# Two scatter streams, norm blocks interleaved with products, edge masks in memory of their own, masks loaded ahead of weights

### What does this kernel compute?

```python
edge_index = jnp.stack([src, dst])
h = jnp.maximum(_layernorm(x, axis=-1), 0.0)
x = x + L0(h, edge_index)      # scores K[src].Q[dst], exp, sum by dst, V; h + attention, batch norm
h = jnp.maximum(_layernorm(x, axis=-1), 0.0)
# L1 = conv(relu(conv(h))), conv(h) = mean_by_dst(h[src]) @ Wl.T + h @ Wr.T + b
x = x + L1(h, edge_index)
h = jnp.maximum(_layernorm(x, axis=-1), 0.0)
# L2 = gelu(batch_norm(sum_by_dst(dinv[src] * dinv[dst] * (h @ W.T)[src]) + b)) + h
x = x + L2(h, edge_index)
h = jnp.maximum(_layernorm(x, axis=-1), 0.0)
# L3: logits = q[src] . k[dst] * scale + edge_attr; softmax over the edges of src; sum of att * v[dst]; @ Wo + bo
x = x + L3(h, edge_index, edge_attr_8)
```

### What does the change do?

The scatters form two streams, tiles 0 to 84 and tiles 85 to 169, each serial in itself; all 170 stand ahead of layer 1's work in GpSimd's program. If edges lie outside their bands, the streams wait for each other. In ln1 the first pass of the first gather group is issued block by block behind each turn; in ln2 and ln3 the product with W and the v product are issued block by block, two blocks behind the turns, and VectorE stores them. Produced blocks then have two PSUM banks in place of four, and turned blocks two. The product with W is stored in hn in place of vn, and its splits come after all ten blocks. The edge masks are made in two buffers that b2 doesn't share. In layer 3's attention, the mask is loaded ahead of the table rows, and the store of the output block and the reload of x ahead of both.

```diff
@@ -192,8 +192,13 @@
                     nc.vector.bn_aggr(mv[0:B, i, :], st[0:B, i, :]).then_inc(aggr, 1)
                     if i >= 1:
                         inverse(i - 1, 1)
+                    if follow and i >= ahead + 3:
+                        follow(dve, i - ahead - 3)
                 inverse(NB - 1, 0)
                 inverse(NB - 1, 1)
+                if follow:
+                    for i in range(NB - ahead - 3, NB):
+                        follow(dve, i)
             def scalar(act):
                 def norm(i):
@@ -217,7 +222,7 @@
                 for i in range(NB - ahead - 1, NB):
                     store(i)
-            def tensor(pe):
+            def tensor(pe, follow=None, beside=None):
                 def turn(i):
                     pe.wait_ge(done, past + i + 1)
                     if i >= banks:
@@ -226,11 +231,16 @@
                         last = nc.tensor.transpose(ps[:, bank0 + i % banks, k * B:(k + 1) * B],
                                                    hout[:, i, k * 128:(k + 1) * 128], ident[0:B, 0:B])
                     last.then_inc(turned, 1)
-                for i in range(NB + ahead):
+                for i in range(NB + ahead + 2):
                     if i < NB and produce:
                         produce(pe, i)
-                    if i >= ahead:
+                    if ahead <= i < NB + ahead:
                         turn(i - ahead)
+                        if beside:
+                            beside(pe, i - ahead)
+                    if follow and i >= ahead + 2:
+                        pe.wait_ge(stored, past + i - ahead - 1)
+                        follow(pe, i - ahead - 2)
             return vector, scalar, tensor, (done, past), (stored, past + NB)
...
@@ -452,11 +462,19 @@
             ready, done = sem(name + "_ready"), sem(name + "_stored")
             groups = [range(u, u + 4) for u in range(0, len(MC), 4)]
-            def pe_(pe, many, packed=None):
+            def block_of_first_pass(pe, i):
+                for u in groups[0]:
+                    m, c0, cn = MC[u]
+                    nc.tensor.matmul(ps[:, u % 8, 0:cn], upper(source[:, i, m * 128:(m + 1) * 128]),
+                                     upper(counts[:, i, c0:c0 + cn]), start=(i == 0), stop=False)
+
+            def pe_(pe, many, packed=None, begun=False):
                 def run(count_parts):
                     for g, group in enumerate(groups):
                         passes = [(part, cpart) for part in range(3) for cpart in count_parts]
                         for n, (part, cpart) in enumerate(passes):
+                            if begun and g == 0 and n == 0:
+                                continue
                             if g == 0 and part and cpart is upper:
                                 pe.wait_ge(parts_ready[part - 1], NB)
                             for u in group:
...
@@ -640,19 +658,20 @@
                 qkv0[1](act, only=u)
-        s_scat = sem("weights_scattered")
-
-        def scatter(pool, first, last):
-
-            for t in range(first, last):
-                if t == 0:
-                    pool.wait_ge(s_fill, 16 * FILL_DMAS)
-                    pool.wait_ge(s_wsum, BATCHES)
-                    pool.wait_ge(e0, 4)
-                else:
-                    pool.wait_ge(s_scat, 16 * t)
+        s_scat = [sem(f"weights_scattered{j}") for j in range(2)]
+        STREAM = TILES // 2
+
+        def scatter(pool, in_bands):
+
+            for n in range(TILES):
+                k, stream = divmod(n, 2)
+                t = stream * STREAM + k
+                if k:
+                    pool.wait_ge(s_scat[stream], 16 * k)
+                if not in_bands and n:
+                    pool.wait_ge(s_scat[1 - stream], 16 * (k + stream))
                 pool.indirect_dma_start(table, bass.IndirectOffsetOnAxis(ap=widx[:, t:t + 1], axis=0), wsum[:, t, :],
-                                        None, compute_op=ALU.add).then_inc(s_scat, 16)
+                                        None, compute_op=ALU.add).then_inc(s_scat[stream], 16)
         SRC_SLOTS, DST_SLOTS = 10, 16
         onehot_src = view(Mem.w, SRC_SLOTS, FOLD // 2, p=B).bitcast(BF16)
...
-        EARLY_SCATTERS = 90
-
         def count_gpsimd(pool):
-            scatter(pool, 0, EARLY_SCATTERS)
+            pool.wait_ge(s_outside, 5)
+            found = pool.value_load(outside)
+            pool.wait_ge(s_fill, 16 * FILL_DMAS)
+            pool.wait_ge(s_wsum, BATCHES)
+            pool.wait_ge(e0, 4)
+            with pool.If(found < 1):
+                scatter(pool, True)
+            with pool.Else():
+                scatter(pool, False)
         def make_onehots(dve):
...
@@ -1162,16 +1192,15 @@
             pool.wait_ge(*h1_turned)
             for i in range(NB):
                 nc.gpsimd.tensor_tensor(xn[:, i, :], xn[:, i, :], b2B, ALU.add).then_inc(s_b2add, 1)
-            scatter(pool, EARLY_SCATTERS, TILES)
         def sage1_tensor(pe):
             pe.wait_ge(s_bn0a, 1)
             pe.wait_ge(s_bn0d, KT - 1)
-            ln1_pe(pe)
+            ln1_pe(pe, beside=g1[4])
             pe.wait_ge(s_x1, NB)
             pe.wait_ge(*h1_turned)
             found = pe.value_load(many[0:1, :], min_val=0, max_val=EDGES)
-            g1[0](pe, found, s_pack)
+            g1[0](pe, found, s_pack, begun=True)
             pe.wait_ge(s_rc, 2)
             pe.wait_ge(g1[3], 8)
...
         z1 = products("z1", turned_units((w[0], aT), (w[1], hT)), store_relu, "a")
         edge_masks = nc.dram_tensor("edge_masks", (N, N), BF16, kind="Internal").ap()
-        made_masks = [view(Mem.turned + j * N // 2, N // 2, p=B).bitcast(BF16) for j in range(3)]
-        s_mmade, s_msaved = sem("mask_made"), [sem(f"mask_saved{j}") for j in range(3)]
+        made_masks = [view(Mem.turned + j * N // 2, N // 2, p=B).bitcast(BF16) for j in range(2)]
+        s_mmade, s_msaved = sem("mask_made"), [sem(f"mask_saved{j}") for j in range(2)]
         def z1_sync(sp):
             for i in range(NB):
                 sp.wait_ge(s_mmade, i + 1)
-                sp.dma_start(edge_masks[i * B:(i + 1) * B, :], made_masks[i % 3]).then_inc(s_msaved[i % 3], 16)
-            for j in range(3):
-                sp.wait_ge(s_msaved[j], 16 * len(range(j, NB, 3)))
+                sp.dma_start(edge_masks[i * B:(i + 1) * B, :], made_masks[i % 2]).then_inc(s_msaved[i % 2], 16)
+            for q in s_msaved:
+                sp.wait_ge(q, 16 * NB // 2)
         def z1_vector(dve):
             dve.wait_ge(s_fill, 16 * FILL_DMAS)
-            dve.wait_ge(s_b2add, NB)
             for i in range(NB):
-                if i >= 3:
-                    dve.wait_ge(s_msaved[i % 3], 16 * (i // 3))
-                nc.vector.tensor_scalar(made_masks[i % 3], counts[:, i, :], 0.0, EMPTY, ALU.is_le, ALU.mult).then_inc(s_mmade, 1)
+                if i >= 2:
+                    dve.wait_ge(s_msaved[i % 2], 16 * (i // 2))
+                nc.vector.tensor_scalar(made_masks[i % 2], counts[:, i, :], 0.0, EMPTY, ALU.is_le, ALU.mult).then_inc(s_mmade, 1)
...
@@ -1285,42 +1313,34 @@
         x2_units = natural_units((w[2], aT), (w[0], vT))
         def produce_x2(pe, i):
-            if i >= 4:
-                pe.wait_ge(s_x2, i - 3)
+            if i >= 2:
+                pe.wait_ge(s_x2, i - 1)
             for j, (left, right) in enumerate(x2_units[i]):
-                last = nc.tensor.matmul(ps[0:B, i % 4, :], left, right, start=(j == 0), stop=(j == len(x2_units[i]) - 1))
+                last = nc.tensor.matmul(ps[0:B, i % 2, :], left, right, start=(j == 0), stop=(j == len(x2_units[i]) - 1))
             last.then_inc(s_x2p, 1)
         ln2_v, ln2_s, ln2_pe, _, h2_turned = norm_and_turn(
-            "ln2", xn, hn, add_bank(s_x2p, s_x2, xn, xn), produce_x2, ahead=2)
+            "ln2", xn, hn, add_bank(s_x2p, s_x2, xn, xn, banks=2), produce_x2, ahead=2, turn_banks=(2, 2))
         def store_scaled(e, u, bank):
-            if e == "a":
-                return nc.scalar.activation(vn[:, u, :], bank, ACT.Copy, scale=dinv[:, u:u + 1])
-            return nc.vector.tensor_scalar(vn[:, u, :], bank, dinv[:, u:u + 1], None, ALU.mult)
-
-        rest3 = [hn[:, i, :] for i in range(NB)]
-        sp3 = split("xw", vn, rest3)
-        xw = products("xw", natural_units((w[1], hT)), store_scaled, "ad", banks=4)
+            return nc.vector.tensor_scalar(hn[:, u, :], bank, dinv[:, u:u + 1], None, ALU.mult)
+
+        rest3 = [vn[:, i, :] for i in range(NB)]
+        sp3 = split("xw", hn, rest3)
+        xw = products("xw", natural_units((w[1], hT)), store_scaled, "d", banks=4, first_bank=4)
         def x2_tensor(pe):
             pe.wait_ge(s_wl[2], 16)
             pe.wait_ge(s_wr2, 16)
+            pe.wait_ge(s_w2, 16)
             pe.wait_ge(g2[3], 12)
-            ln2_pe(pe)
-            pe.wait_ge(s_w2, 16)
-            pe.wait_ge(s_x2, NB)
-            pe.wait_ge(*h2_turned)
-            xw[0](pe)
```

(86 more changed lines are left out.)

### What did one profiled run look like?

The page is one execution under the profiler, slowest core; times in us unless marked ns, Lnnn a source line. Parts: engine busy times, 40 slices in busy tenths (PEclk is TensorE's granted clock), DMA queues, the critical chain, the costliest instruction groups (busy, mean ns, idle before and its releaser), DMA issues. The chain is left out here.

```text
span 1422.0 us, 19818 instructions
## 1 busy us (share of the span) xinstructions
PE 1306.8 (92%) x8064; PEld 732.4 (52%) x8064; DVE 851.2 (60%) x1417; ACT 518.2 (36%) x882; POOL 536.5 (38%) x244
## 2 busy tenths in 40 slices
PE   5999979999999679998999999959998999999998
PEld 3656753332323255554444444545445777767775
DVE  6898867878787794003412243371117878888885
ACT  5117863434344340011001211161015656665664
POOL 0000000455555455563455553545204444444443
PEclk9999999999999979999999999979999999999999
DMA  7579999211100311102211113111708687787740
GB/s 209 193 236 328 328 333 323 41 3 2 2 3 2 87 14 2 3 2 89 61 3 2 2 2 105 3 3 2 189 33 203 135 183 170 178 183 175 176 106 23
DMA packets 103925, 147.07 MB, mean 103 GB/s; under 512 B 72985, under 2 KB 73615, under 8 KB 101297
## 3 DMA queue, kind: packets, MB, share of 16 engines
q1 hardware_dynamic: 32911, 144.35, 36.9%
q0 software_dynamic: 70720, 1.06, 5.0%
q10 hardware_dynamic: 195, 0.27, 0.1%
HBM read 86.24 MB, written 59.05 MB: 102 GB/s over the span
## 5 line engine op out<-in xcount | busy, mean ns | idle before, releaser
L654 POOL DMA_INDIRECT edge_weights<-mem x170 | 362.4, 2132 | 616.9 <-DMA edge_weights<-mem 616.7
L400 PE MATMUL ps<-mem 128*128 128x417 f32 (+2 forms) x816 | 319.5, 551 | 7.8 <-ACT mem L1437 2.6
L1562 POOL TENSOR_TENSOR mem<-mem 125x1250 f32<-125x1250 f32 x40 | 148.7, 3718 | 253.0 <-ACT mem L1654 253.0
L400 PEld LDWEIGHTS ps<-mem 128*128 128x128 f32 (+1 forms) x816 | 157.1, 194 | 156.7 <-issue 150.3
L469 PE MATMUL ps<-mem 125*128 125x417 bf16 (+1 forms) x1080 | 206.5, 353 | 7.0 <-ACT mem L206 2.1
L469 PEld LDWEIGHTS ps<-mem 125*128 125x128 bf16 x1080 | 105.8, 98 | 107.7 <-issue 12.8
L1654 ACT ACTIVATE mem<-mem 125x1250 f32<-125x1250 f32 x80 | 108.2, 1353 | 127.9 <-DVE mem L1698 127.8
L1698 DVE CUSTOM_DVE_ANT_0 mem<-ps,mem 125x1251 f32<-125x1251 f32 x80 | 113.6, 1458 | 40.8 <-PE ps L1574 33.6
L999 ACT ACTIVATE mem<-ps 125x834 f32<-125x834 f32 (+1 forms) x120 | 98.4, 862 | 100.5 <-PE ps L894 100.5
L1053 DVE TENSOR_TENSOR mem<-mem 125x834 f32<-125x834 f32 (+1 forms) x120 | 123.3, 1028 | 4.1
L894 PE MATMUL ps<-mem 64*125 64x417 f32 (+1 forms) x480 | 104.2, 546 | 11.4 <-issue 6.8
(11 more groups left out here) (161 smaller groups left out, 1295.8 us busy)
## 6 DMA issues: line engine op xcount, KB each, us to landing
edge_weights<-mem SPq DMA_DIRECT2D x12, 4072.0 KB, 44.2
mem<-edge_weights SPq DMA_DIRECT2D x10, 4375.0 KB
mem<-edge_keys_row SPq DMA_DIRECT2D x10, 1062.5 KB, 5.6
mem<-edge_weights SPq DMA_DIRECT2D x10, 507.8 KB
mem<-in_x SPq DMA_DIRECT2D x10, 448.0 KB
edge_masks<-mem SPq DMA_DIRECT2D x10, 305.2 KB
mem<-edge_masks SPq DMA_DIRECT2D x10, 273.4 KB
edge_weights<-mem POOLq DMA_INDIRECT x170, 3.6
```

Of the source, the lines that this page charges most:

```text
L400: last = nc.tensor.matmul(bank(u)[:, 0:right.shape[-1]], left, right, start=(j == 0), stop=(j == len(pairs) - 1))
L654: pool.indirect_dma_start(table, bass.IndirectOffsetOnAxis(ap=widx[:, t:t + 1], axis=0), wsum[:, t, :], None, compute_op=ALU.add).then_inc ...
L1562: nc.gpsimd.tensor_tensor(p, p, weights[i % 2][:, :, 2 * pr + 1], ALU.mult).then_inc(s_wp, 1)
```

### How fast was the old version?

| what | value |
|---|---|
| median time of 3 runs | 1427.82 us |
| profiled execution | 1423.87 us |
| its span | 1422.0 us |
| mean granted TensorE clock | 0.974 of full speed |
| TensorE matmul (PE) busy | 1306.8 us, 92% |
| VectorE (DVE) busy | 851.2 us, 60% |
| ScalarE (ACT) busy | 518.2 us, 36% |
| GpSimd (POOL) busy | 536.5 us, 38% |
| mean DMA rate | 103 GB/s |

### What did the forecast say?

The prediction took TensorE, busy for 1306.8 of 1422.0 us, to bound the kernel. Its terms, 11 (ln1) + 6 (ln3) + 3 (ln2) + 6 (clock) + 8 (waits) = 34 us, gave 1394 us, between 1374 and 1414 us.

### What happened to the run time?

Run time went down by 3.1%.

The kernel after takes 1381.76 us (median of 4 runs, 1379.56 to 1386.02), against 1427.37 us for the kernel before, timed beside it: a ratio of 0.9686 (95% interval 0.9659 to 0.9713), 3.1% faster. The profiled spans are 1422.0 and 1379.3 us, 42.7 us apart.

A forecast was written before the change was run, and what follows sets the result against it.

The forecast's parts named there:

- The scatters taken as a small wait: Layer 3's bias-weight scatters: two in about 3.6 us, about 360 us in all; TensorE felt only some 3 us of the first wait.
- ln1, mis-sized: In ln1, 40 matmuls of the first gather group, 353 ns each or 14 us, move into 18 us idle: 11 us off.
- ln2 and ln3: ln2 idles only at its end, 3 us; in ln3 the 22 us v product moves into 11 us of idle time, 6 us.
- The clock: In filled stretches of the norms the clock stays up, so work at 0.75 and 0.80 and what follows gets some 6 us faster.
- The attention: Layer 3's attention: masks ahead of table rows remove most of the late mask and part of 8.2 us waiting; together 8 us.
- The other side: Nonstop scatters slow VectorE in layer 0's attention, b2 additions reach ln2 late: 40 us lost, 1434 us; chance of slower 0.07.

### Why was the prediction right, and where it was not?

**The main cause.** The change is worth 45.6 us, and most of it hangs on the scatters of layer 3's bias weights. In one serial stream they were a second path, almost as long as TensorE's own. Behind their end, at about 994 us, SyncE issued the first table rows (4.9 MB), and behind those the save of x; and q, the last product ahead of layer 3's scores, goes into x's memory, so it can't be stored before x is saved. In the four traces of kernels with one stream, q's first store stands between 1040.9 and 1049.0 us, whatever TensorE had gained ahead of it. With the three interleaved norms alone the kernel took 1432.53 us against 1432.32 us: TensorE came earlier to q and waited there for 18.3 us, and the first scores came at 1075.2 us, against 1075.0 us in a kernel without interleaving on the same chip. With everything but the second stream (80 of the 170 scatters again behind b2's additions) it took 1420.65 us, hardly less than the 1421.07 us of the attention's new order of loads alone, and TensorE waited 27.5 us at q. Two streams end the scatters at about 692 us; q's first store moved to 1004.2 us, and the wait for the saved x is gone.

The parts then add up step by step, on two chips on which the kernel before takes the same 1432.3 and 1432.5 us: with the new order of loads in the attention 1421.07 us, with two streams and the masks' own memory besides 1395.27 us, with the interleaving besides 1383.35 us. That is 11.3, 25.8 and 11.9 us. The two streams weren't run alone: by the starts of TensorE's instructions, 15.5 of the 25.8 us lie in the turn back and the second gather, where the masks' own memory works, and 8.7 us in the stage that ends with q. Without the second stream the first part is lost in the wait at q.

**Direction and size.** The forecast was 34 us faster, 1394 us in a range from 1374 to 1414 us; the time is 1381.76 us. Direction and range held, but the terms were off in both directions and partly made up for each other: that the sum came within 12 us is in part luck.

**The scatters taken as a small wait.** The prediction said that TensorE felt only some 3 us of the wait for the saved x, and took no more than that for the scatters. For the kernel before that reading is right: 2.6 us in its trace. The step that failed is that I read the price of the chain from the wait that it caused before, and not how far the rest could move ahead of it. The sign was ScalarE's 49.6 us of waiting for the saved x: it ended at 1040.9 us, by the scatters and the loads behind them, so what TensorE gains ahead of it is lost there. The prediction added up its terms as if each paid by itself; with one stream, the interleaving paid nothing.

**A term that the sum left out.** The prediction didn't mention the edge masks' own memory. Before, the buffers of the masks held b2, a bias of layer 1, until GpSimd had added it, behind 90 scatters, so VectorE made the masks late and came late to copying the turned blocks of z1, layer 1's inner result, which TensorE turns back and which are then split for the second gather. With memory of their own the masks are made earlier. In the traces the turn back and split fell from 10.6 to 5.5 us, and the second gather from 71.7 to 67.9 us, as its first 10 us no longer ran at a granted clock of 0.71, between the two levels of 1.2 and 2.4 GHz, after TensorE's idle gap. Together 8.8 us, and more where the scatters are slower: TensorE's wait for those copies was 3.9 us in the trace of before and 10.4 and 13.8 us in two kernels on a second chip that still shared the memory; in those that didn't it is gone. With one stream this gain, too, ends in the wait at q.

**ln1, mis-sized.** The prediction took 11 us for moving 40 matmuls of the first gather into the idle time of ln1, the norm ahead of it; undoing it costs 3.9 us. Two errors stand behind that. First, 40 times the mean duration of 353 ns isn't the engine's time, since matmuls overlap: 91 of them take 17.12 us in the trace after, 0.19 us each, so 40 are 7.5 us of work and not 14. The Trainium skill says in "Trainium Kernel Development and Optimization", section Performance Expectations, that matmul busy time tells little of the distance to the limit because matmuls are pipelined; the trace agrees, with 353 ns for one matmul and 0.19 us from one to the next. Second, the norm itself became longer: from its first transposes to the start of the gather proper it took 22.3 us before (498.1 to 520.4 us) and 28.0 us after (499.4 to 527.4 us), 5.7 us more. The gather's rest took 59.8 us instead of 70.1 us. Whether the smaller number of banks or the matmuls between the turns slows the norm, no run here tells apart.

**ln2 and ln3, a little more than forecast.** The prediction took 3 and 6 us for moving the product with W into ln2 and the v product into ln3; undoing both costs 11.4 us. By the starts of the stages, on the same chip, that is 7.0 us in ln2 and 5.2 us in ln3, so it is the term of ln2 that was too small. The moved work was mis-sized here too, but the other way: the page counts each of these fp32 matmuls as two instructions, so the product with W or v, 40 matmuls in the program, is 80 instructions in the trace, and 24 of them take 10.46 us, as this line of TensorE's timeline after shows:

```profile
828.22 10.46 PE L410 MATMUL ps<-mem 128*125 128x512 f32 x24
```

That is 0.44 us each, 35 us a product and not 22 us. That is long enough to fill what idles between the blocks; what stays is the idle time ahead of ln3's first block, 8.6 us in both traces, as the prediction said.

**The clock.** The prediction gave 6 us for filled stretches that keep the clock up. The granted clock rose where the gaps went: from 520 to 530 us it is 1.00 after and was 0.72 before, from 820 to 830 us 1.00 and 0.70. From 911 to 936 us it is still 0.73, around the wait that stayed. No run prices the clock by itself; it is part of what undoing the interleaving costs.

**The attention.** The prediction gave 8 us for the late mask, for TensorE's wait for masked scores and for its wait for the saved x together, with the mask's place ahead of the table rows as the cause. The new order of loads alone made the kernel 11.3 us faster (13.7 us by the ratio), and its attention took 344.2 us instead of 355.6 us. TensorE's wait for masked scores fell from 8.2 to 1.3 us. The term was somewhat too small, and it left out a wait: besides the mask, which was late once, for 5.5 us, VectorE waited seven times, 19.3 us in all, for the x that is reloaded for a block's output. Half of TensorE's wait (4.0 us) stood right behind those. The reload moved ahead of the loads in the same edit, and no run tells its share from the mask's.

**The other side didn't come.** The prediction feared that scatters without a pause would slow VectorE in layer 0's attention and bring b2's additions late to ln2. The stretch up to ln1 is 499.4 us against 498.1 us. The additions now begin at 692.6 us and not at 631.5 us, but end at about 705 us, ahead of ln2, whose products start at 731.1 us. The margin is smaller than I had reckoned. I took 3.6 us for two scatters, one in each stream, and 360 us for all; two take 5.2 us on average, and all 443 us.

### What carries over to other kernels?

A wait of 2.6 us on the busiest engine can hide a second chain of nearly the same length. Before adding up gains ahead of a point where two chains meet, look up when the other chain arrives there; everything gained beyond that is lost, and the change that shortens the other chain shows its worth only together with the rest. Ask also what stands at the end of the other chain: here the save of x stood behind 4.9 MB of table rows, and moving it ahead of them was not tried. Take the time of moved matmuls from starts in the timeline, not from count times mean duration. In a loop of loads, look for every small transfer that waits its turn behind large ones: a mask, but also the reload of x, which VectorE waited for in seven blocks.

### What did the runs show of the hardware?

- Two streams of serial scatters don't halve the time. One scatter keeps GpSimd busy for 2.0 us and lands 3.6 us after its issue (medians). One stream took 3.9 us from one to the next by the median and 4.3 us on average, b2's additions left out; two streams took 442.6 us for all 170, or 2.6 us each on average, with GpSimd busy for 364.6 us of it. The Trainium skill says in "Perfetto Trace Analysis", section DMA Instruction — SWDGE (GPSIMD), that the profiler ends such an instruction when its descriptors are made and not when the data has moved; the 2.0 and 3.6 us here agree.
- The kernel before took 1427.4 us on one chip and 1432.3 and 1432.5 us on two others, the kernel after 1381.8 and 1383.4 us. On the second and third chip the slowest run is 9 to 15 us above the fastest in kernels with one stream (5 to 18 runs each), and 2 to 5 us in kernels with two (4 runs each); on the first chip it is 3.6 and 6.5 us, with 4 runs of each kernel. In two traces from the second chip b2's additions, behind 90 serial scatters, began 6 to 9 us later than on the first (637.3 and 640.1 us, against 631.5 us), and the turn back behind the masks with them; the last scatter began at 998.6 and 998.9 us against 991.2 us. But in a third trace from the second chip it began at 991.9 us. Whether chips differ in the pace of their scatters, or only runs, so few traces can't settle.
- A TensorE that had nothing to do for 27.5 us was granted a clock of 0.52 and 0.50 in the two idle stretches of 10 us, the lower of its two levels. In the 10 us in which it started again it got 0.61 on average, and from 1050 to 1060 us 1.00.
